# Mixture of experts in a fused two-layer block: tokens sorted by expert into 39 tiles instead of all experts for all tokens

## What was changed

Only the two chosen experts of a token are computed. Behind the router logits, positions are counted with small matmuls; each expert's tokens get a range of rows padded to full tiles, and during attention 0 GpSimd scatters the normed rows with 32 indirect DMAs into `sorted_x` in DRAM, which was cleared before. After attention 0 and its projection TensorE goes through 39 tiles of 128 rows, each with the expert read into a register that addresses its weights; the rows are the stationary operand of the up product, the weights the moving one, in plain fp32, and the bias comes from a bf16 product with ones. Results go to `sorted_y`, 32 indirect DMAs gather them back, and VectorE adds them with the gates. The layer-1 pieces of batches 0 to 2 and the weight quantisation, which lay between the experts, now stand by themselves: the quantisation on VectorE ahead of `project(0)`, the batches behind the tiles. Both expert weights (2 MB each) load in the first steps of attention 0; before, the up weights loaded at the start and were split on GpSimd.

```diff
+SCATTERS = 3
...
+MT = (2 * B * T + E * (P - 1)) // P
+XG = 4
+NG = -(-MT // XG)
...
-            of_batch(0, weights_share)
-            with eng.Fori(1, B) as b:
-                of_batch(b, lambda p: batch_share(b - 1, p))
+        SHARES = (0, 1, 2, 3, 4, 5, MID + 2, 6, 7, 8, 9, 10, MID + 7, 16)
+
+        def all_batches(eng, batch_share):
+            with eng.Fori(0, B - 1) as b:
+                for p in SHARES:
+                    batch_share(b, p)
             batch_share(B - 1, 0)
...
+            sp.wait_ge(s_const, 1)
+            sp.dma_start(sorted_x.rearrange("(p r) d -> p r d", p=P),
+                         zero[:].unsqueeze(1).to_broadcast([P, MT, D])).then_inc(s("cleared"), 16)
+
+            def load_experts():
+                sp.dma_start(wup[:], a["w_up"]).then_inc(s_w["experts"], 16)
+                sp.dma_start(wdn[:], a["w_down"]).then_inc(s_w["experts"], 16)
+                sp.wait_ge(s_const, 5)
+                sp.dma_start(bias_parts.rearrange("k g p -> g k p"), b_parts[:]).then_inc(s("b_stored"), 16)
...
+                sp.wait_ge(s("scattered"), 16 * 2 * NT)
+                load_tiles(0)
+                load_tiles(1)
+                for g in range(NG):
+                    if g + 2 < NG:
+                        load_tiles(g + 2)
+                    n = min(XG, MT - g * XG)
+                    sp.wait_ge(s("y_moved"), g * XG + n)
+                    sp.dma_start(sorted_y[g * XG * P:(g * XG + n) * P].rearrange("(j p) d -> p j d", p=P),
+                                 y_sb[g % 2][:, 0:n]).then_inc(s_ys[g % 2], 16)
...
-                        sp.wait_ge(s("wup_split"), 2)
-                        sp.dma_start(wdn[:], a["w_down"]).then_inc(s_w["wdn"], 16)
+                        load_experts()
...
-            pool.tensor_copy(wup_hi[:], wup).then_inc(s("wup_split"), 1)
-            pool.wait_ge(s("wup_split"), 1)
-            pool.tensor_tensor(wup_lo[:], wup, wup_hi[:].bitcast(F32), ALU.subtract).then_inc(s("wup_split"), 1)
...
+            def scatter(i):
+                t, k = i // 2, i % 2
+                pool.indirect_dma_start(out=sorted_x, out_offset=bass.IndirectOffsetOnAxis(place_i[:, k, t:t + 1], 0),
+                                        in_=xn_all[:, t], in_offset=None).then_inc(s("scattered"), 16)
+
+            def gather_back():
+                for i in range(2):
+                    pool.wait_ge(s_ys[i], 16 * ((NG + 1 - i) // 2))
+                for b in range(B):
+                    for t in range(TB * b, TB * (b + 1)):
+                        for k in range(2):
+                            pool.indirect_dma_start(
+                                out=y_back[:, k, t], out_offset=None, in_=sorted_y,
+                                in_offset=bass.IndirectOffsetOnAxis(place_i[:, k, t:t + 1], 0)
+                            ).then_inc(s_back[b], 16)
...
+                    if n == 0:
+                        if k == -1:
+                            pool.wait_ge(s("placed"), 1)
+                            pool.wait_ge(s("cleared"), 16)
+                            pool.wait_ge(s("normed", 0), NT)
+                        for i in range(max(SCATTERS * (k + 1), 0), min(SCATTERS * (k + 2), 2 * NT)):
+                            scatter(i)
...
-            def up(b, e):
-                for u in range(UT):
-                    g = e * UT + u
-                    act.wait_ge(s("up_mm"), b * (E * UT) + g + 1)
-                    act.wait_ge(s("down_mm"), b * E + e - 1 + ROWS_FREE)
-                    act.activation(arena[:, (e % 2) * UT + u], ps[g % UPB][:], ACT.Gelu,
-                                   bias=b_up[:, g:g + 1]).then_inc(s("gelued"), 1)
...
+            quantized_weights()
+
+            def move_tile(j):
+                act.wait_ge(s("xg_turned"), j + 1)
+                if j >= 4:
+                    act.wait_ge(s("up_mm"), j - 3)
+                act.activation(xg_t[j % 4], ps[6 + j % 2][:, 0:P], ACT.Copy).then_inc(s("xg_moved"), 1)
+
+            def gelu_tile(j):
+                act.wait_ge(s("up_mm"), j + 1)
+                if j >= 2:
+                    act.wait_ge(s("hid_turned"), j - 1)
+                act.activation(hid_up[j % 2], ps[j % 2][:], ACT.Gelu).then_inc(s("gelued"), 1)
+
+            for i in range(MT + 1):
+                if i < MT:
+                    move_tile(i)
+                if i >= 1:
+                    gelu_tile(i - 1)
+            all_batches(act, batch_share)
             attend(1)
...
+                dve.wait_ge(s("pv_done", 0), NCH)
+                dve.wait_ge(s_w["w_rows"], 16 * 5)
+                dve.wait_ge(s("w_pad"), 2)
+                block_scales(wq_rows, nb, step)
+                grid_cells(wq_rows, nb, step)
+                grid_values(hidden_of(0), nb, step)
...
+                for k in range(2):
+                    link(dve.tensor_tensor(top[:, k], top[:, 2 + k], place[:], ALU.mult))
+                link(dve.tensor_reduce(place_f[:], top[:, 0:2], AX_X, ALU.add))
+                dve.tensor_copy(place_i[:], place_f[:]).then_inc(s("placed"), 1)
+                link(dve.tensor_tensor(owner[:], starts[:].unsqueeze(2).to_broadcast([P, MT, E]),
+                                       end.unsqueeze(1).to_broadcast([P, MT, E]), ALU.is_ge))
+                link(dve.tensor_reduce(owner_f[:], owner[:], AX_X, ALU.add))
+                dve.tensor_scalar(owner_i[:], owner_f[:], float(E - 1), None, ALU.min).then_inc(s("owned"), 1)
...
+            largest_two()
+            places_of_tokens()
             attend(0)
+            quantized_weights()
             project(0)
+
+            def move_hidden_tile(j):
+                dve.wait_ge(s("hid_turned"), j + 1)
+                if j >= 2:
+                    dve.wait_ge(s("down_mm"), j - 1)
+                dve.tensor_copy(hid_t[j % 2], ps[2 + j % 2][:]).then_inc(s("hid_moved"), 1)
+
+            def move_result(j):
+                g = j // XG
...
+            def move_result(j):
+                g = j // XG
+                dve.wait_ge(s("down_mm"), j + 1)
+                if g >= 2:
+                    dve.wait_ge(s_ys[g % 2], 16 * (g // 2))
+                dve.tensor_copy(y_sb[g % 2][:, j % XG], ps[4 + j % 2][:, 0:D]).then_inc(s("y_moved"), 1)
...
+            def combine(b):
+                dve.wait_ge(s_back[b], 16 * 2 * TB)
+                for k in range(2):
+                    if k == 1:
+                        dve.wait_ge(s("combined"), (2 * b + 1) * TB)
+                    for t in range(TB * b, TB * (b + 1)):
+                        dve.scalar_tensor_tensor(x[:, t], y_back[:, k, t], tops[:, 3 + k, t:t + 1], x[:, t],
+                                                 ALU.mult, ALU.add).then_inc(s("combined"), 1)
...
-            all_experts(dve, lambda b, e: None, down, weights_share, batch_share)
+            dve.wait_ge(s_w["small"], 16 * len(SMALL))
+            for b in range(B - 1):
+                combine(b)
+                for p in SHARES:
+                    batch_share(b, p)
+            combine(B - 1)
+            batch_share(B - 1, 0)
             attend(1)
...
+                def up_tile(j, e):
+                    pe.wait_ge(s("xg_moved"), j + 1)
+                    if j >= 2:
+                        pe.wait_ge(s("gelued"), j - 1)
+                    pe.matmul(ps[j % 2][:], onesb[:], b_rows[:, bass.ds(e * U, U)], start=True, stop=False)
+                    pe.matmul(ps[j % 2][:], xg_t[j % 4], wup[:, bass.ds(e * U, U)], start=False, stop=True
+                              ).then_inc(s("up_mm"), 1)
+
+                def turn_hidden_tile(j):
+                    pe.wait_ge(s("gelued"), j + 1)
+                    if j >= 2:
+                        pe.wait_ge(s("hid_moved"), j - 1)
+                    for u in range(UT):
+                        ins = pe.transpose(ps[2 + j % 2][:, u * P:(u + 1) * P], hid_up[j % 2][:, u * P:(u + 1) * P],
+                                           ident[:])
+                    ins.then_inc(s("hid_turned"), 1)
+
+                def down_tile(j, e):
+                    pe.wait_ge(s("hid_moved"), j + 1)
+                    if j >= 2:
+                        pe.wait_ge(s("y_moved"), j - 1)
+                    for u in range(UT):
+                        ins = pe.matmul(ps[4 + j % 2][:, 0:D], hid_t[j % 2][:, u * P:(u + 1) * P],
+                                        wdn[:, bass.ds(e * UT + u, 1)].rearrange("p u d -> p (u d)"),
+                                        start=(u == 0), stop=(u == UT - 1))
+                    ins.then_inc(s("down_mm"), 1)
...
-                def up(b, e):
-                    for u in range(UT):
-                        g = e * UT + u
-
-                        ago = 2 if g < 2 else UPB
-                        pe.wait_ge(s("gelued"), b * (E * UT) + g - ago + 1 + UP_FREE)
...
-                        pe.matmul(o, wup_hi[:, g * P:(g + 1) * P], hi, start=True, stop=False)
```

(145 more changed lines are left out.)

160 lines of the change are left out of this document (65 added, 95 removed).

## What the kernel has to compute

```python
logits = jnp.einsum('bsd,ed->bse', x, w_router)
top_vals, top_idx = jax.lax.top_k(logits, 2)
router_weights = jax.nn.softmax(top_vals, axis=-1)
up = jnp.einsum('eud,bsd->bseu', w_up, x) + b_up        # E=8, U=512, D=128
h = jax.nn.gelu(up, approximate=False)
down = jnp.einsum('edu,bseu->bsed', w_down, h) + b_down
sel = jnp.take_along_axis(down, top_idx[..., None], axis=2)
return jnp.einsum('bskd,bsk->bsd', sel, router_weights)
```

## Baseline

| | before |
|---|---|
| median of 3 runs | 686.03 us (682.0 to 687.18) |
| span of the profiled execution | 683.0 us |
| TensorE busy (PE) | 611.9 us, 90% |
| VectorE busy (DVE) | 404.5 us, 59% |
| ScalarE busy (ACT) | 317.2 us, 46% |
| GpSimd busy (POOL) | 97.5 us, 14% |
| TensorE's share of the chain that ended last | 76% |

### One profiled run, no edit

One profiled execution on the slowest core, in us unless ns is written; L12 is line 12 of the kernel. 1 busy time (PEld: TensorE's weight loads), 2 busy tenths in 40 slices (PEclk: granted clock), 3 DMA queues, 4 the chain that ended last, 5 costly groups with the idle time before them and its releaser, 6 DMA issues.

```text
span 683.0 us, 13951 instructions
## 1 busy us (share of the span) xinstructions
PE 611.9 (90%) x4745; PEld 435.5 (64%) x4745; DVE 404.5 (59%) x922; ACT 317.2 (46%) x546; POOL 97.5 (14%) x325
## 2 busy tenths in 40 slices
PE   2284899999999989999999999999995886998996
PEld 2271345555555456899988998998894553655554
DVE  7946678777777312511838564854667669455542
ACT  1051245656666731453556456344731363444453
POOL 8600112112112100000000000000001212223220
PEclk9985579999999995999999999999997996999999
DMA  6025412122121010000001000000021112222202
GB/s 224 0 76 187 169 53 61 49 69 63 46 68 36 3 33 1 1 1 0 1 1 48 1 0 23 23 0 0 23 92 35 50 59 81 74 72 80 87 13 62
DMA packets 18662, 33.58 MB, mean 49 GB/s; under 512 B 1656, under 2 KB 13760, under 8 KB 18368
## 3 DMA queue, kind: packets, MB, share of 16 engines
q1 hardware_dynamic: 18624, 33.08, 15.2%
HBM read 25.34 MB, written 7.34 MB: 48 GB/s over the span
## 4 chain that ended last, share of the span: by engine, by line
PE 76%; DVE 11%; DMA 6%; ACT 3%; issue 2%; SPq 1%; DVEq 0%; ACTq 0%
PE bank L1368 17%; PE bank L1258 8%; PE bank L1224 8%; PE bank L1211 7%; PE bank L1240 7%; DMA k_ring<-k_rows 5%; PE bank L1358 4%; PE bank L1360 4%; PE bank L1359 4%; PE bank L1172 3%; PE bank L1331 2%; PE bank L1144 2%; DVE mx L971 2%; PE bank L1329 1%; DVE rs L718 1%
## 5 line engine op out<-in xcount | busy, mean ns | idle before, releaser
L971 DVE TENSOR_REDUCE mx<-bank 128x3 f32<-128x480 f32 (+4 forms) x304 | 163.1, 568 | 78.8 <-PE bank L1211 74.0
L634 ACT ACTIVATE arena<-bank 128x512 f32<-128x512 f32 (+1 forms) x240 | 139.6, 590 | 113.4 <-PE bank L1211 110.5
L1224 PE MATMUL bank<-k_ring,q_ring 72*128 72x160 bf16 (+4 forms) x512 | 102.2, 290 | 30.1 <-DMA k_ring<-k_rows 14.9
L1368 PEld LDWEIGHTS bank<-wdn,arena 128*128 128x128 f32 x1024 | 119.2, 192 | 3.5
L1368 PE MATMUL bank<-wdn,arena 128*128 128x128 f32 x1024 | 119.9, 275 | 0.0
L681 ACT ACTIVATE arena<-bank,b_up 128x512 f32<-128x512 f32 x128 | 84.6, 689 | 61.9 <-PE bank L1360 61.7
L1240 PE MATMUL bank<-q_ring,k_ring 75*128 75x160 bf16 (+4 forms) x512 | 94.5, 273 | 2.8 <-ACT arena L634 2.1
L1224 PEld LDWEIGHTS bank<-k_ring,q_ring 72*128 72x128 bf16 x512 | 38.6, 103 | 90.1 <-DVE mx L971 44.8
L1258 PE MATMUL bank<-arena,v_aug 128*32 128x160 f32 (+4 forms) x1024 | 78.5, 384 | 0.9 <-ACT arena L634 0.8
L1211 PE MATMUL bank<-mask_q,identb 128*128 128x256 bf16 (+3 forms) x240 | 76.5, 319 | 0.0
L1054 DVE SCALAR_TENSOR_TENSOR x<-bank,gates,x 128x128 f32 (+1 forms) x128 | 37.6, 349 | 65.7 <-PE bank L1368 63.9
(11 more groups left out here) (191 smaller groups left out, 724.4 us busy)
## 6 DMA issues: line engine op xcount, KB each, us to landing
q_ring<-q_rows SPq DMA_DIRECT2D x32, 288.0 KB
k_ring<-k_rows SPq DMA_DIRECT2D x32, 288.0 KB
wdn<-in_w_up SPq DMA_DIRECT2D x1, 2048.0 KB, 8.9
wdn<-in_w_down SPq DMA_DIRECT2D x1, 2048.0 KB, 8.2
q_rows<-parts SPq DMA_DIRECT2D x15, 128.0 KB
k_rows<-parts SPq DMA_DIRECT2D x5, 384.0 KB, 2.6
q_rows<-arena SPq DMA_DIRECT2D x9, 128.0 KB
k_rows<-arena SPq DMA_DIRECT2D x3, 384.0 KB, 7.0
```

Source lines behind the costliest of these rows:

```text
L634: act.activation(probs[n][k % 2][:, f, 0:w], banks[(k * nf + f) % len(banks)][:, 0:w], ACT.Exp, scale=SCALE).then_inc(s("exped", n), 1)
L971: ins = dve.tensor_reduce(dst, bank[:, at:at + count * w].rearrange("p (a w) -> p a w", w=w), AX_X, ALU.max)
L1224: pe.matmul(bank[:, at:at + w], q_ring[0:KR, r, h, P * t:P * (t + 1)], k_ring[0:KR, r, h, hi - w:hi], start=(i == 0), stop=False, skip_gro ...
L1368: ins = pe.matmul(ps[4 + e % 2][:, t * D:(t + 1) * D], arena[:, (e % 2) * UT + u, t * P:(t + 1) * P], wdn[:, e * UT + u], start=(u == 0), ...
```

## On the chip

New time over old: 1.071, so slower.

| | before | after |
|---|---|---|
| median | 686.13 us (682.0 to 687.18, 4 runs) | 728.99 us (727.97 to 739.27, 4 runs) |
| ratio after / before | | 1.071, 95% interval 1.059 to 1.084 |
| span of the profiled execution | 683.0 us | 726.2 us |
| PE / DVE / ACT / POOL busy | 611.9 / 404.5 / 317.2 / 97.5 us | 539.6 / 412.2 / 267.9 / 153.3 us |

The ratio counts only the fast runs of each kernel, so it is not the quotient of the medians, 1.062.

The account below looks back on a forecast made before the run. TensorE was taken to bound the expert stage, and mostly one chain the uncovered batch shares: attention to 245, projection 27, tiles 133, store and gathers 14, shares 144, remainder 169 give 732, plus a few us for weight loads: 738 us, range 705 to 775.

Parts of the forecast that it names:

- The direction: Whole kernel: slower by over 1% with chance 0.88, within 1% 0.05, faster by over 1% 0.07.
- Tiles: Expert stage on TensorE: 39 tiles at 3.4 us each, 3.1 before register and weight loads, 133 us in all.
- Pieces of batches 0 to 2: Layer-1 shares behind the tiles, with nothing beside them: three batches, mostly one chain, 144 us in all.
- The 48 us a batch: One batch share alone: 30 us VectorE, 12 ScalarE, some 13 TensorE, mostly one chain with q, k, v overlap.
- Projection with quantisation: Projection after attention 0, with the weight quantisation now ahead of its additions on VectorE: 27 us.
- The exchange: Between tiles and batch shares: last store and the first eight gathers, 14 us.
- The 4 MB of weights: Expert weights ahead of the ring loads in one queue: a few us, taking the sum from 732 to 738.
- The strongest case for the other side: Whole kernel at 679 us, not slower: tiles at 3.1 us (121), quantisation hidden (20), shares of 38 us (114).

## Review

### Why the prediction held, and where its terms missed

**The cause.** The new kernel is 43 us slower (729.0 against 686.1 by the medians) because the layer-1 pieces of batches 0 to 2 lost their cover. Before, they lay between the experts, where TensorE was busy in every microsecond, and cost only their own TensorE time; with the experts reduced to a block of 39 tiles of sorted tokens, a batch can start only when all tiles are done, stored and gathered. With nothing else changed, the old kernel with these pieces behind the experts took 807.1 us instead of 685.9: a batch of pieces had added 13 us to the experts and took 53 alone. The sorted tiles then win part of it back: 729.0 is 78 us below 807.1, a comparison of two whole kernels that differ in the loads, the front and the weight quantisation too.

The two profiled executions, 43.2 us apart, add up the same way. Before, the expert stage with all pieces ran for 244 us, from its first product to the last addition at 514.3:

```profile
270.27 0.79 PE bank L1358
```

After, the tiles take 99.2 us, the exchange 14.5 and the three batches of pieces 164.6, together 34 more. The projection and the start of the tiles take 7 more, the end of attention 0 comes 1.4 later, and the rest takes 0.3 more. The tiles save less than the count of products suggests. With all experts computed, 128 rows of one expert cost 1.58 us (6.31 for 512 rows, in the run with the pieces behind the experts), and this was done 128 times, 202 us. Now there are 39 tiles (32 full ones would hold all rows, the others are padding), but each costs 2.52 us: the five turns (0.55 us) and the bias product (0.22) are new, and the up product in plain fp32 takes 0.86 us where the f32r products took about 0.68 for 128 rows.

**The direction and the sum.** The prediction was 738 us within 705 to 775, slower with a chance of 0.88; 729.0 came. Two of its terms missed, by 34 and 21 us with opposite signs, and so the total looks better than the steps were: with only the tiles put right the sum would have been 704 us, just below the range. The direction rested on the pieces standing alone, and that step held.

**Tiles: 133 us forecast, 99 measured. This is the step that failed.** The prediction charged a turn of 128 columns like an fp32 product of 128 columns, 0.22 us. An fp32 product shows as two records, a turn as one; turns start 0.11 us apart, and five of them per tile cost 0.55 us instead of 1.11. It also added 0.3 us per tile for the register load and the weight loads; the trace shows neither, TensorE was busy for all 80 us from 280 to 360. A tile is 2.5 us, not 3.4.

**Pieces of batches 0 to 2: 144 us forecast, 165 measured.** The 48 us a batch came from busy times taken where the granted clock was 1.00. Alone the pieces leave TensorE idle for over half of the time (22.9 us busy in 54.8, at a mean grant of 0.63), and its products, now on the chain, ran mostly at 1.2 instead of 2.4 GHz: two fp32 products of 352 columns of the gated FFN took 2.7 us instead of 1.4. With TensorE kept busy by products that nobody reads, a batch took 48.4 us at a grant of 1.00, and the kernel 711.9 us. The Trainium skill ("TensorE: Matmul & The Clock Gate", Part 1) says that the lower rate is the default and activity releases it, so that idle gaps are paid in the products behind them; here, in a run with shorter fillers, a gap of 4.2 us was followed by six turns in 1.54 us; with longer ones the gap was 0.3 us and the same six turns took 0.87. The runs agree.

**Projection with quantisation: 27 us forecast, 33 measured, and for other reasons.** The forecast put a little on top of the old projection for the weight quantisation ahead of VectorE's additions. Moved among the tiles it gained nothing (728.3 us): the projection ran on a TensorE mostly at half clock and hid it. The 33 us are 27.9 for the projection itself, 2.0 for TensorE's turns of the quantised weights and 3.1 until the first up product. In the kernel before, the projection took 24.9 us and the first expert product came 0.8 later. Its products fell to half clock about 11 us behind the end of attention 0, after the change about 7; why, no run here shows. The quantisation becomes a wait only once attention ends sooner: with the expert weights loaded late TensorE then stood for 5.7 us.

**The exchange: 14 us forecast, 14.5 measured.** From the last tile's end at 378.1 the last store took 2.3 us to land, GpSimd began 0.8 us later, eight gathers at 1.25 us and 2.5 us of landing followed. The remaining 24 gathers, 30 us of GpSimd, were hidden under the first batch.

**The 4 MB of weights: "a few us" forecast, 9 measured, of which 1.4 arrived.** A 24 KB store took 13.5 us to land behind 4 MB of weights in SyncE's queue, SyncE waited for it, and a ring load issued behind it landed 8.2 us after its start. TensorE still had work for most of this time and stood for 9.6 us; with the weights loaded late attention 0 ended at 236.8 us instead of 246.0. But the front had become shorter, which the prediction did not have: the first store of q rows is issued at 31.4 us instead of 41.7. There the split of the up weights on GpSimd is gone, behind which two small VectorE steps had stood for 3.1 and 8.7 us (see the last section). Without the stop attention ended 8 us sooner than before the change, so the two nearly cancel, and it ended at 246 instead of 245. The Trainium skill ("DMA: Bandwidth & Descriptors", Queues, rings and completion order) says that each DMA engine consumes a queue's descriptors in ring order; a store of 24 KB that lands only after two loads of 2 MB agrees.

**The strongest case for the other side, 679 us,** had pieces of 38 us and tiles of 3.1. The tiles were even shorter, but a batch of pieces took 48.4 us even at a granted clock of 1.00, and that kernel took 711.9 us, still slower than before.

### What to carry to other kernels

Work that hides another stage's chain is worth more than its own time: before shrinking it, ask what lies under it, and price that at its length alone. Here a batch of pieces cost 13 us of TensorE under the experts and 53 without them. Price it also at the clock that its engine will then get: busy times from a stretch where TensorE is never idle are too low for a stretch where it waits, here by 6.4 us in 55.

A wait in the chain is not yet a loss: ask how long the limiting engine stood. Here the chain had 13.5 and 8.2 us of DMA in a row, and TensorE was idle for 9.6.

Read the cost of an operation from rows of that operation: a turn of fp32 rows is one record and half the price of a product of the same size.

### What the runs showed of the hardware

A TensorE stream with each tile's weights addressed by a register read from SBUF shows no gap: 39 such reads, 2.5 us apart, and TensorE busy throughout. Indirect DMAs of 128 rows of 512 bytes take GpSimd 0.95 us each and start 1.25 us apart; the gathers landed in 2.5 us. A low clock can hide a cost: the projection's half clock just covered the quantisation on VectorE, so that moving the quantisation alone gained nothing, and where the projection came sooner and kept the full clock for longer, the quantisation became a wait of 5.7 us.

In the kernel before, a VectorE step of 12 elements per partition took 8.66 us, from 19.40 to 28.06 us, and ended with a GpSimd subtraction of 4,096 elements that had begun 0.2 us ahead of it; one of 3.11 us ended with GpSimd's cast before. Engine, line, operation and time, of the kernel before:

```profile
15.54 3.60 POOL L476 CAST wup_hi<-wdn 128x4096 fp32r<-128x4096 f32 x1
...
15.78 0.23 DVE L715 RECIPROCAL rs<-rs 128x12 f32<-128x12 f32 x1 [0.28 <-ACT rs L660]
16.05 3.11 DVE L716 TENSOR_TENSOR rs<-rs 128x12 f32<-128x12 f32 x1
...
19.22 8.81 POOL L478 TENSOR_TENSOR wup_lo<-wdn,wup_hi 128x4096 fp32r<-128x4096 f32 x1
19.40 8.66 DVE L718 TENSOR_SCALAR rs<-rs 128x12 f32<-128x12 f32 x1
```

After the change the cast and the subtraction are gone, and the same two steps take 0.17 us each:

```profile
16.06 0.17 DVE L804 TENSOR_TENSOR rs<-rs 128x12 f32<-128x12 f32 x1
...
16.47 0.17 DVE L806 TENSOR_SCALAR rs<-rs 128x12 f32<-128x12 f32 x1
```

The Trainium skill ("SBUF — State Buffer", Who interferes with whom) says that VectorE and GpSimd share a port pair, that only some VectorE instructions need it, and that the engine that issues first holds it for its whole instruction while the other blocks fully. The rows agree: both long steps were issued behind GpSimd's instruction and ended with it, and the reciprocal ran in 0.23 us beside the cast. In both kernels a step just ahead, of 12 elements too, took 3.6 us and ended with a GpSimd memset. No run here put the split back alone.
